# A vision tower with four experts: listed rows kept as f16 halves and turned by a transposing transfer, norm scale and shift folded into the experts' first layers

### What is the reference?

```python
def _ln(x, g, b): ...                      # mean and variance over 192, eps 1e-5
def _L0_ffn_ref(x, ln1_g, ..., exp_b2):    # x: 64 x 196 tokens of 192
    E, HID, NEXP, TOPK = 192, 768, 4, 2
...
    x = x + gelu(x @ mlp_w1 + mlp_b1) @ mlp_w2 + mlp_b2
    xm = _ln(x, ln2_g, ln2_b)
    logits = xm @ gate_w.T + gate_b
    topv, topi = jax.lax.top_k(logits, TOPK)
    gates = jax.nn.softmax(topv, axis=-1)
    comb = einsum('bnk,bnke->bne', gates, one_hot(topi, NEXP))
    for e in range(NEXP):
        he = gelu(xm @ exp_w1[e] + exp_b1[e])
        oe = he @ exp_w2[e] + exp_b2[e]
        moe_out = moe_out + comb[..., e:e + 1] * oe
    return x + moe_out

h = tok(x)                                 # patches, norm, 768 -> 192, norm
h = h + attn(layernorm(h))
h = h + _L0_ffn_ref(layernorm(h))          # a second attention, then the lines above
```

### Which lines change?

In the first pass the normed row goes into a new buffer `xnf` in f32 (PE's transposes for the gate read that). ScalarE copies it as f16 into the row that is scattered, and VectorE writes the difference as f16 beside it: columns 0 to 191 high, 192 to 255 the low half of the last 64, 256 to 383 the low half of the first 128, then the weights and the number. A listed row has 200 words where it had 264. In the second pass SP issues a transposing transfer of 256 rows by 384 f16 columns straight into `xe` [128, 3, 256], and a small load of weights and numbers; PE's transposes, ScalarE's scale and shift and VectorE's split are gone. The norm's scale is multiplied into the experts' first weights as they are split, and its shift is multiplied through these weights on PE (12 one-column f32 matmuls for each expert, in the first pass) and added to the bias.

```diff
@@ -1563,7 +1563,10 @@
...
     SPARE = n_exp - 1
     NT = 2 * NU + SPARE
-    DUP, COMB, ID, RW = dim, dim + tail, dim + tail + n_exp, dim + tail + n_exp + 4
+    HIGH, LOW_TAIL, LOW, META = dim, dim + tail, dim + tail + P, 400
+    WORDS = META // 2
+    COMB, ID = LOW // 2, LOW // 2 + n_exp
+    assert dim - P == tail == 64 and LOW == 3 * P and ID < WORDS
     sizes = [5] * 8 + [2, 2, 2, 1, 1, 1]
     RING = 10
...
@@ -1580,7 +1583,8 @@
...
     I32, U32 = mybir.dt.int32, mybir.dt.uint32

-    listed = nc.dram_tensor("f_listed", (n_exp * CAP + SPARE * T, RW), F32, kind="Internal").ap()
+    listed = nc.dram_tensor("f_listed", (n_exp * CAP + SPARE * T, WORDS), F32, kind="Internal").ap()
+    listed16 = listed.bitcast(F16)

     with ExitStack() as ctx:
...
@@ -1633,7 +1637,10 @@
...
         rstd = sb("rstd", [P, 2], F32)
         spacer = sb("spacer", [P, 1], F32)
-        xr = sb("xr", [P, 2 * RING, RW], F32)
+        xr = sb("xr", [P, 2 * RING, WORDS], F32)
+        xr16 = xr.bitcast(F16)
+        xnf = [sb(f"xnf{i}", [P, 2, 256], F32) for i in range(3)]
+        g16 = sb("g16", [P, 2], F32)
         xf = sb("xf", [P, 2, T], F32)
         hf = [sb(f"hf{i}", [P, 2, T], F32) for i in range(3)]
...
@@ -1763,6 +1769,7 @@
...
                 if n >= 2:
                     sp.wait_ge(w_lo, 2 * (n - 1))
+                    wait(sp, fold_s, n - 2)
                 sp.dma_start(w1f[n % 2][:, 0, :], w1s[f][0:P]).then_inc(w_in[n % 2], 16)
                 for part in range(2):
...
@@ -1822,9 +1829,10 @@
...
             for i in range(NT):
                 at = sp.value_load(row_i[0:1, i:i + 1], min_val=0, max_val=n_exp * CAP + (SPARE - 1) * T)
-                wait(sp, tg_s, i - 2)
+                wait(sp, e1_s, 3 * (i - 2))
+                sp.dma_start_transpose(xe[i % 3][:], listed16[bass.ds(at, T), 0:LOW]).then_inc(xe_s[i % 3], 16)
                 wait(sp, gate_s, i - 2)
-                sp.dma_start(xg[i % 3][:], listed[bass.ds(at, T), :].rearrange("(t p) d -> p t d", p=P)).then_inc(xg_s[i % 3], 16)
+                sp.dma_start(xg[i % 3][:], listed[bass.ds(at, T), LOW // 2:WORDS].rearrange("(t p) d -> p t d", p=P)).then_inc(xg_s[i % 3], 16)
             sp.wait_ge(add_s[0], 16 * NT)
             sp.wait_ge(add_s[1], 16 * NT)
...
@@ -1912,6 +1920,7 @@
...
                 act.wait_ge(small_in, 16 * n_small)
                 act.mul(b2f[:], b2f[:], WSCALE).then_inc(w_sc, 1)
+                act.mul(g16[:], gcol[:], WSCALE).then_inc(g16_s, 1)
                 act.wait_ge(g_t, 1)
                 act.copy(gf[:, 0, :], pg[:, 0:n_exp]).then_inc(g_f, 1)
...
@@ -1919,7 +1928,12 @@
...
                 f = LAYERS[n]
                 act.wait_ge(w_in[n % 2], 16 * W_DMAS * (n // 2 + 1))
-                act.mul(w1h[:, f], w1f[n % 2][:], WSCALE).then_inc(w_hi, 1)
+                if n == 0:
+                    act.mul(w1h[:, f], w1f[n % 2][:], WSCALE).then_inc(w_hi, 1)
+                else:
+                    act.wait_ge(g16_s, 1)
+                    act.mul(w1h[:, f, 0], w1f[n % 2][:, 0, :], g16[:, 0:1])
+                    act.mul(w1h[:, f, 1], w1f[n % 2][:, 1, :], g16[:, 1:2]).then_inc(w_hi, 1)
                 act.mul(w2h[:, f], w2f[n % 2][:], WSCALE).then_inc(w_hi, 1)

...
@@ -1937,6 +1951,13 @@
...
                     act.activation(hh[u % 2][:, c, :], src, ACT.Gelu, bias=b1c[:, MLP, c:c + 1], scale=1.0 / WSCALE).then_inc(hh_s, 1)
                     act.activation(hf[pair][:, c % 2, :], src, ACT.Gelu, bias=b1c[:, MLP, c:c + 1], scale=1.0 / WSCALE).then_inc(hf_s, 1)
+
+            def high_rows(u):
+                at = 2 * (u % RING)
+                wait(act, xn_s, XN * u + 2)
+                for j in range(4):
+                    wait(act, sc_s[j], 16 * (u - RING + 1))
+                act.copy(xr16[:, at:at + 2, 0:dim], xnf[u % 3][:, :, 0:dim]).then_inc(split_s, 1)

             def affine_tokens(u):
...
@@ -1957,6 +1978,7 @@
...
                     hidden(s, 0)
                 if 3 <= s < NU + 3:
+                    high_rows(s - 3)
                     affine_tokens(s - 3)
                 if s + 1 < NU:
...
@@ -1970,13 +1992,6 @@
...
                     act.activation(th[:, 0:m], dlg[:, 0:m], ACT.Tanh).then_inc(th_s, 1)

-            def affine_rows(i):
-                wait(act, tg_s, i + 1)
-                wait(act, el_s, 2 * i)
-                for part in range(2):
-                    act.activation(xf[:, part, :], tg[i % 2][:, part * T:(part + 1) * T], ACT.Identity,
-                                   scale=gcol[:, part:part + 1], bias=bcol[:, part:part + 1]).then_inc(ef_s, 1)
-
             def expert_hidden(i, pair, e):
                 q = 3 * i + pair
...
@@ -1986,15 +2001,13 @@
...

             act.wait_ge(tab_s, TABLES)
-            affine_rows(0)
+            act.wait_ge(bias_s, n_exp)
             for i in range(NT + 1):
                 if i >= 1:
...
                     e = act.value_load(expert_i[0:1, i:i + 1], min_val=0, max_val=n_exp - 1)
                     expert_hidden(i, 0, e)
-                    if i + 1 < NT:
-                        affine_rows(i + 1)
                     expert_hidden(i, 1, e)

...
@@ -2011,10 +2024,25 @@
...
             def low_parts(n):
                 f = LAYERS[n]
-                for j, (wf, wh, wl) in enumerate(((w1f[n % 2], w1h, w1l), (w2f[n % 2], w2h, w2l))):
-                    dve.wait_ge(w_hi, 2 * n + j + 1)
-                    dve.scalar_tensor_tensor(out=wl[:, f], in0=wf[:], scalar=WSCALE, in1=wh[:, f],
+                dve.wait_ge(w_hi, 2 * n + 1)
+                if n == 0:
+                    dve.scalar_tensor_tensor(out=w1l[:, f], in0=w1f[0][:], scalar=WSCALE, in1=w1h[:, f],
                                              op0=ALU.mult, op1=ALU.subtract).then_inc(w_lo, 1)
+                else:
+                    dve.wait_ge(g16_s, 1)
+                    for part in range(2):
+                        ins = dve.scalar_tensor_tensor(out=w1l[:, f, part], in0=w1f[n % 2][:, part, :], scalar=g16[:, part:part + 1],
+                                                       in1=w1h[:, f, part], op0=ALU.mult, op1=ALU.subtract)
+                    ins.then_inc(w_lo, 1)
+                dve.wait_ge(w_hi, 2 * n + 2)
+                dve.scalar_tensor_tensor(out=w2l[:, f], in0=w2f[n % 2][:], scalar=WSCALE, in1=w2h[:, f],
+                                         op0=ALU.mult, op1=ALU.subtract).then_inc(w_lo, 1)
+
+            def folded_bias(n):
+                f = LAYERS[n]
+                dve.wait_ge(small_in, 16 * n_small)
+                dve.wait_ge(fold_s, n)
+                dve.tensor_tensor(b1c[:, f, :], b1c[:, f, :], pg[:, 16 + CH * f:16 + CH * f + CH], ALU.add).then_inc(bias_s, 1)

             def low_tokens(u):
...
@@ -2050,20 +2078,30 @@
...

             def normed(u):
-                at = 2 * (u % RING)
                 wait(dve, rsqrt_s, RSQRT_OPS * (u + 1))
-                for j in range(4):
-                    wait(dve, sc_s[j], 16 * (u - RING + 1))
+                wait(dve, tm_s, u - 2)
+                wait(dve, split_s, 3 * (u - 2))
                 for t in range(2):
-                    dve.tensor_scalar(xr[:, at + t, 0:dim], x4[u % 3][:, t, :], mv[:, t, 0:1], rstd[:, t:t + 1],
+                    dve.tensor_scalar(xnf[u % 3][:, t, 0:dim], x4[u % 3][:, t, :], mv[:, t, 0:1], rstd[:, t:t + 1],
                                       ALU.subtract, ALU.mult).then_inc(xn_s, 1)
                 dve.wait_ge(xn_s, XN * u + 2)
-                dve.tensor_copy(xr[:, at:at + 2, DUP:DUP + tail], xr[:, at:at + 2, P:dim]).then_inc(xn_s, 1)
+                dve.tensor_copy(xnf[u % 3][:, :, dim:256], xnf[u % 3][:, :, P:dim]).then_inc(xn_s, 1)
+
+            def low_rows(u):
+                at = 2 * (u % RING)
+                wait(dve, split_s, 3 * u + 1)
+                dve.tensor_tensor(xr16[:, at:at + 2, HIGH:LOW_TAIL], xnf[u % 3][:, :, P:dim], xr16[:, at:at + 2, P:dim],
+                                  ALU.subtract).then_inc(split_s, 1)
+                dve.tensor_tensor(xr16[:, at:at + 2, LOW_TAIL:LOW], xnf[u % 3][:, :, 0:P], xr16[:, at:at + 2, 0:P],
+                                  ALU.subtract).then_inc(split_s, 1)

             def logits(u):
...
                 wait(dve, pg_s, u + 1)
                 wait(dve, route, PRE * batch_of[u])
+                for n in range(1, NF):
+                    if u == prep_step(n) - 3:
+                        folded_bias(n)
                 dve.tensor_tensor(lg[:, at:at + 2, :], pg[:, 0:2 * n_exp].rearrange("p (t e) -> p t e", t=2),
                                   gb[:].unsqueeze(1).to_broadcast([P, 2, n_exp]), ALU.add).then_inc(lg_s, 1)
...
@@ -2213,15 +2253,6 @@
...
             dve.wait_ge(tab_s, TABLES)

-            def split_rows(i):
-                wait(dve, ef_s, 2 * (i + 1))
-                wait(dve, e1_s, 3 * (i - 1))
-                dve.tensor_copy(eh[i % 2][:], xf[:]).then_inc(eh_s, 1)
-                dve.wait_ge(eh_s, i + 1)
```

(68 more changed lines are left out.)

### Where does the old version spend its time?

One profiled execution on the slowest core, in us unless ns is written; L12 is line 12 of the kernel. 1 busy time (PEld: TensorE's weight loads), 2 busy tenths in 40 slices (PEclk: granted clock), 3 DMA queues, 4 the chain that ended last, 5 costly groups with the idle time before them and its releaser, 6 DMA issues. The chain is left out here.

```text
span 3069.2 us, 95505 instructions
## 1 busy us (share of the span) xinstructions
PE 2733.7 (89%) x31491; PEld 2120.4 (69%) x31491; DVE 2308.7 (75%) x5324; ACT 1874.6 (61%) x3798; POOL 1685.0 (55%) x1959
## 2 busy tenths in 40 slices
PE   5888789999999998998999858999967999999998
PEld 5888555555555555555555538899956888888887
DVE  5988678788878887788888726877765777777776
ACT  5777466666666766666666637777743444444443
POOL 3667545545455666566666441566773444444444
PEclk9999789999999999899999969999988999999999
DMA  6655356676666667667677635444433444444443
GB/s 166 181 156 155 89 119 162 143 158 151 151 157 152 169 168 165 144 164 171 164 173 163 150 82 138 142 144 142 150 130 73 68 66 65 67 65 67 65 68 46
DMA packets 515433, 395.07 MB, mean 129 GB/s; under 512 B 223136, under 2 KB 488386, under 8 KB 515138
## 3 DMA queue, kind: packets, MB, share of 16 engines
q1 hardware_dynamic: 431426, 310.47, 41.3%
q0 software_dynamic: 38496, 46.38, 8.6%
q10 hardware_dynamic: 45216, 34.34, 4.7%
HBM read 232.59 MB, written 155.42 MB: 126 GB/s over the span
## 5 line engine op out<-in xcount | busy, mean ns | idle before, releaser
L892 DVE TENSOR_REDUCE a_mx<-a_mxp 98x4 f32<-98x784 f32 x768 | 747.9, 974 | 278.1 <-PE a_mxp L1092 275.1
L663 ACT ACTIVATE a_pt<-a_st 98x784 f32<-98x784 f32 x768 | 634.2, 826 | 351.4 <-PE a_st L1078 350.5
L1907 POOL DMA_INDIRECT out_dram<-f_yo,f_idg x202 | 331.3, 1640 | 422.7 <-DVE f_yo L2248 386.1
L551 POOL TENSOR_TENSOR a_cf<-a_ctxs,a_rec 128x1176 f32<-128x1176 f32 x64 | 171.5, 2680 | 446.4 <-DMA a_rec<-a_recip 446.4
L1985 ACT ACTIVATE f_hf<-f_bank,f_b1c 128x256 f32<-128x256 f32 x606 | 253.7, 472 | 236.5 <-PE f_bank L1218 236.3
L1107 PE MATMUL a_pv<-a_pt,a_vp 98*32 98x196 f32 x6144 | 359.7, 353 | 5.6 <-issue 4.2
L1078 PE MATMUL a_st<-a_qst,a_kst 49*128 49x196 f16 x3072 | 267.4, 253 | 78.8 <-DMA a_qst<-a_mrow 54.3
L2410 PE MATMUL f_bank<-f_w2h,f_hh 128*128 x1212 | 299.9, 247 | 20.5 <-DVE f_hl L2232 19.9
L2411 PE MATMUL f_bank<-f_w2h,f_hl 128*128 x1212 | 298.4, 246 | 0.0
L2412 PE MATMUL f_bank<-f_w2l,f_hh 128*128 x1212 | 298.1, 246 | 0.0
L1092 PE MATMUL a_mxp<-a_kst,a_qst 48*128 48x196 f16 x3072 | 265.3, 251 | 27.4 <-DVE a_mx L892 23.1
(11 more groups left out here) (315 smaller groups left out, 8258.8 us busy)
## 6 DMA issues: line engine op xcount, KB each, us to landing
a_rec<-a_recip SPq DMA_DIRECT2D x256, 147.0 KB, 4.8
t_rows<-in_x_dram SPq DMA_DIRECT2D x84, 392.0 KB, 5.9
a_qst<-a_qk SPq DMA_DIRECT2D x256, 110.2 KB, 3.1
a_kst<-a_qk SPq DMA_DIRECT2D x256, 110.2 KB, 3.9
f_xg<-f_listed SPq DMA_DIRECT2D x101, 264.0 KB
a_qk<-a_qkh SPq DMA_DIRECT2D x128, 196.0 KB, 3.0
a_qk<-a_qkl SPq DMA_DIRECT2D x128, 98.0 KB, 3.3
a_qk<-a_qkh SPq DMA_DIRECT2D x128, 98.0 KB, 2.5
```

The source lines that it names most:

```text
L663: act.activation(pt[k % PT][:].rearrange("p j a t -> p j (a t)"), st_ps[0:half_t, :, 0:unit_t], ACT.Exp, scale=sm_scale).then_inc(exp_s, 1)
L892: dve.tensor_reduce(mx[:, a, :, 2 * p:2 * p + 2].rearrange("p q j -> p j q"), mx_ps[0:half_t, :, 0:unit_t].rearrange("p j (q t) -> p j q t ...
L1907: pool.indirect_dma_start(out, bass.IndirectOffsetOnAxis(ap=idg[i % 3][:, t:t + 1], axis=0), yo[i % 3][:, t, :], None, compute_op=ALU.add) ...
```

### How fast was the old version?

| what | value |
|---|---|
| time, median of 3 runs | 3074.54 us (3057.07 to 3074.85) |
| the profiled execution's own time | 3070.94 us |
| its span in the trace | 3069.2 us |
| PE busy over the span | 2733.7 us (89%) |
| DVE busy | 2308.7 us (75%) |
| ACT busy | 1874.6 us (61%) |
| POOL busy | 1685.0 us (55%) |
| row load of the second pass | x101, 264.0 KB each |

### What happened to the run time?

Run time stayed within half a per cent, up by 0.41%.

The changed kernel took 3081.72 us (median of 28 runs, 3062.02 to 3097.89), the kernel before 3071.44 us (28 runs). The ratio is 1.0041, 95% interval 1.0023 to 1.0059: slower by 0.4%. The profiled execution took 3079.23 us.

A forecast was written before the change was run, and what follows sets the result against it. The prediction took both passes to be bound by TensorE (PE). Its terms, -46 (transposes) - 5 (waits) + 10 (shift's products) + 3 (hand-overs) = -38 us, gave 3036 us, between 3005 and 3085.

The forecast's parts named there:

- its term: Second pass: 46 us off for the transposes and 5 us off for waits, 51 us shorter.
- its terms: First pass: 10 us added by the shift's products and 3 us by later hand-overs, 13 us in all.
- TensorE bounds the second pass: Second pass, steady part: PE sets the pace, busy 292.0 of 300 us at full clock, 7.27 us a tile.
- 0.46 us of transposes in each of 101 tiles: Second pass: without the turn's four f32 transposes the next product starts 0.46 us earlier, 46 us over 101 tiles.
- 5 more for waits: Second pass: without scale, shift and split, waits for the hidden halves shrink a little, counted at 5 us.
- The shift's products: First pass: 48 one-column f32 matmuls on PE, weight loads 207 ns each like the gate's, add 10 us.
- Hand-overs in the first pass: First pass: added VectorE and ScalarE work may make later hand-overs cost 3 us in all.
- 6.6 as I wrote: First pass: a unit lasts 6.6 us, to which VectorE's subtractions and ScalarE's copy add about 0.6 us.
- The border between the passes: Between the passes: first tile skips turn, affine and split but awaits the transposing transfer; counted as nothing.
- The rival that I named: Second pass: transposing transfer slower than 7.27 us sets the pace; 8.5 us gives 3212 us; slower by over 1%: 0.20.

### Why was the prediction wrong?

The prediction was 3036 us, 38 us faster, with a range from 3005 to 3085; measured was 3081.72 us against 3071.44, 0.4% slower. The range held the time, the direction was wrong. That the range held it is luck: the second pass gave 33 us less than its term, the first pass lost 18 us more than its terms, and only 5.6 us came back at the border.

**Main cause: the work taken off TensorE in the second pass was hardly worth anything there, because a loop through three buffers set the pace.** The step that failed: TensorE bounds the second pass, so 0.46 us of transposes in each of 101 tiles are 46 us off the time, and 5 more for waits. A tile went from 7.27 only to 7.10 us, and the pass became 17.9 us shorter instead of 51. VectorE's gates of a tile wait until the accumulating output transfers of three tiles back have landed, and those rows were weighted one tile before: 1.44 us until they are weighted and GpSimd starts, 3.44 us for GpSimd to issue two transfers, 2.16 us to land, 7.04 us in all. With a fourth buffer for the weighted rows, their numbers and gates, the changed kernel ran at 6.42 us a tile and took 3028.07 us. The same fourth buffer in the kernel before gave 7.04 us a tile and 3049.61 us. So without the loop the work taken off, which is the turn, the scale and shift and the split, is worth 0.62 us a tile in the steady part. From first to last accumulating transfer these two kernels took 707.0 and 651.6 us: it is worth 55.4 us there, close to the 51 of the prediction. The size of the term was about right; what failed was that TensorE would set the pace once the work was gone. With three buffers two thirds of it turned into waiting. Why a tile gains 0.62 us and not the 0.46 of the transposes was not tried.

**PE busy 292.0 of 300 us was read as "bound by PE".** It was nearly so: two limits stood within 0.23 us a tile of each other. The one not seen could be read before the change: VectorE waited for the accumulating transfers in 44 of the 98 tiles that have such a wait, 19.7 us in all, and in one tile the loop from gates to gates took 7.34 us (2602.24 to 2609.58), as long as the tile.

**The shift's products cost 24.5 us instead of 10.** The step was 48 one-column f32 matmuls at 207 ns. The products' own time came out about right, by luck: the row counts passes, of which an f32 product has two, and a pass takes 0.155 us and not 0.207, so that 96 passes are 14.9 us. With the clock full they and the new hand-overs made the first twelve steps from unit to unit 11.0 us longer; TensorE of the kernel before had stood in these steps for 2.5 us at a wait for VectorE, with a short fall of the clock behind it, and the kernel with the products in pieces had neither. The rest, 13.5 us, was not in the sum at all. It is the granted clock: it fell from 1.00 to 0.50 during each expert's run of twelve one-column products, four times, and the dense products behind them ran at half rate for some microseconds. With the same products in pieces of two to four between dense ones the clock stayed at 1.00, and the twelve steps took 115.4 us instead of 128.9 (104.4 before). The Trainium skill, in TensorE: Matmul & The Clock Gate, Part 1, names the same two levels and ties the gate to how busy the engine has been; this case's trace agrees on the levels (0.50 and 1.00), but here no wait stood before the lower one: PE's records fill 10.00 of 10 us in the stretch where the clock fell, and what the engine did before was one-column products.

**Hand-overs in the first pass were 3 us in the sum and 6.1 us in the trace** (307.0 and 313.1 us from unit 13 to the last). They lie in one step of five: a batch of five units took 41.8 us before and 42.5 changed, with 9.8 and 10.5 us for its longest step. Which of the added pieces on ScalarE and VectorE makes them was not tried. The unit is 8.4 us long there and not 6.6 as I wrote; nothing of the sum hung on it.

**The border between the passes was counted as nothing and gave 5.6 us** (25.7 and 20.1 us from the last scatter to the first accumulating transfer; with a fourth buffer in either kernel 25.8 and 20.1). The first tile goes from the transfer straight to its products; that this is the reason was not tried.

**The rival that I named, a transposing transfer too slow for the tiles, did not come.** With four buffers its median time from issue to landing was 3.0 us, half a tile, and the plain load's 2.8 us in the kernel before with four buffers. It isn't free: by the queue's share of 16 engines in 400 us (18.5% for 57 tiles, 14.0% for 55 before) a tile's load takes 1.30 us of all engines instead of 1.02, though it moves 0.205 MB instead of 0.270.

Put together: +24.5, +6.1 and +0.8 in the first pass (the last up to the last scatter), -5.6 at the border, -17.9 in the second pass are +7.9 us, against +8.0 from the first unit to the end in the two traces and +10.3 in the medians.

### What carries over to other kernels?

Before work is taken off the busiest engine, look for the next limit: follow one buffer from its fill to the wait that frees it, add up the durations, and compare the sum with the period of the loop. Here 7.04 to 7.34 us stood beside 7.27, and a fourth buffer was worth 54 us in the changed kernel and 24.5 in the kernel before. Then look for the limit after that: GpSimd's turn of issuing and landing, 6.15 us, stood right behind TensorE's 6.42. A run of narrow products on TensorE is better cut into pieces between dense ones: here twelve in a row cost 13.5 us through the clock, beside 11.0 us for the products and hand-overs themselves.

### What did the runs show of the hardware?

The granted clock of TensorE fell to half while the engine's records show no gap: from 1879.80 on it did one-column f32 products, each pass 0.155 us after the other, from about 1882.7 on the passes came at 0.26 us, and dense products ran at half rate until about 1889.5. Four times twelve products did it in the two kernels that had them in a row (changed, and changed with four buffers), each time before the twelve were through; in the two that had them in pieces the clock showed no fall from 1860 to 2010 us. The kernel before has none of these products. Its clock fell once between 1862 and 2010 us, for 3 to 4 us from about 1937 on, right after TensorE had waited 2.51 us for VectorE.

A transposing transfer of 256 rows by 384 f16 columns occupies its queue's issuer for 1.24 us, where the plain load took 0.38. The queue views of 2500 to 2900 us follow: changed kernel, kernel before, and the changed kernel with four buffers, which has the time to landing (us, last column):

```profile
q1 hardware_dynamic: 61104, 11.68, 18.5%
...
f_xe<-f_listed SPq DMA_TRANSPOSE x57
```

```profile
q1 hardware_dynamic: 14960, 14.87, 14.0%
```

```profile
f_xe<-f_listed SPq DMA_TRANSPOSE x63, 3.0
```

Per megabyte the load of a tile took 1.7 times the engine time of the plain one (1.30 us for 0.205 MB, 1.02 us for 0.270 MB; the small load of weights and numbers is in the first figure). The Trainium skill, in Advanced Engine Details and Errata, X-Bar Transpose (TRN2), says that such transfers are as fast as regular ones. By the time to landing they nearly are (3.0 us against 2.8, for less data); by the engines' time they are dearer, which did not hold up TensorE with four buffers (busy 299.66 of 300 us).
